# A depthwise 3x3 convolution of 64 channels: five of its six tap matmuls moved to ScalarE, GpSimd and VectorE

**Trace summary.** One profiled execution on the slowest core, in us unless ns is written; L12 is line 12 of the kernel. 1 busy time (PEld: TensorE's weight loads), 2 busy tenths in 40 slices (PEclk: granted clock), 3 DMA queues, 4 the chain that ended last, 5 costly groups with the idle time before them and its releaser, 6 DMA issues. The chain is left out here.

```text
span 3433.0 us, 46367 instructions
## 1 busy us (share of the span) xinstructions
PE 2959.7 (86%) x18268; PEld 1603.8 (47%) x18268; DVE 2187.3 (64%) x2328; ACT 2323.2 (68%) x2585; POOL 1004.7 (29%) x564
## 2 busy tenths in 40 slices
PE   3898886979999888788999989687999988969799
PEld 2444444435545445444554544543555444454355
DVE  5467666885428667687462957768635376677870
ACT  2877684468677777448777778644868777854584
POOL 0036103742005501473101630256300262026530
PEclk9999997989999999899999999988999999989899
DMA  2001583500110267440020037552002004845101
GB/s 68 22 1 52 143 223 103 159 10 0 65 38 1 66 172 199 126 118 10 0 94 8 0 106 187 172 148 71 5 17 85 1 5 138 195 155 159 28 0 56
DMA packets 137228, 274.97 MB, mean 80 GB/s; under 512 B 17139, under 2 KB 93622, under 8 KB 137014
## 3 DMA queue, kind: packets, MB, share of 16 engines
q1 hardware_dynamic: 137014, 272.01, 28.6%
HBM read 194.07 MB, written 77.88 MB: 79 GB/s over the span
## 5 line engine op out<-in xcount | busy, mean ns | idle before, releaser
L1495 DVE SCALAR_TENSOR_TENSOR work<-region,cols,work 128x768 f32<-128x768 f32 x288 | 373.4, 1297 | 54.6 <-ACT work L906 36.5
L687 POOL TENSOR_TENSOR region<-region 128x768 f32<-128x768 f32 x96 | 230.8, 2405 | 323.9 <-ACT region L865 317.6
L663 POOL TENSOR_TENSOR work<-work,region 128x768 f32<-128x768 f32 x96 | 173.8, 1810 | 468.0 <-ACT work L804 468.0
L1022 PE MATMUL psum<-region,m_fc 128*128 128x384 f32 x768 | 288.2, 499 | 10.3 <-ACT work L972 10.3
L1291 PE MATMUL psum<-work,m_fc 128*128 128x384 f32 x768 | 282.7, 492 | 0.0
L1430 DVE TENSOR_TENSOR psum<-work,psum 128x768 f32<-128x768 f32 x96 | 92.3, 962 | 274.6 <-PE psum L1105 271.7
L220 DVE SCALAR_TENSOR_TENSOR region<-region,cols 128x768 f32<-128x768 f32 x192 | 240.5, 1253 | 4.0
L972 ACT ACTIVATE work<-psum,cols 128x768 f32<-128x768 f32 x192 | 172.9, 900 | 92.1 <-PE psum L1022 87.3
L1022 PE MATMUL psum<-work,m_avg 128*128 128x384 f32 x576 | 220.0, 506 | 14.6 <-ACT work L827 7.2
L1022 PE MATMUL psum<-region,m_cen 128*128 128x384 f32 x384 | 163.4, 552 | 74.4 <-DVE region L1608 42.3
L1022 PEld LDWEIGHTS psum<-region,m_fc 128*128 128x128 f32 x768 | 146.5, 195 | 124.8 <-ACT work L972 33.8
(11 more groups left out here) (226 smaller groups left out, 7163.1 us busy)
## 6 DMA issues: line engine op xcount, KB each, us to landing
work<-scratch_cpe SPq DMA_DIRECT2D x192, 196.0 KB, 4.6
work<-scratch_dwc SPq DMA_DIRECT2D x192, 196.0 KB, 4.0
work<-scratch_lepe SPq DMA_DIRECT2D x192, 196.0 KB, 4.1
region<-in_tab_ch SPq DMA_DIRECT2D x48, 768.0 KB, 6.0
region<-in_x SPq DMA_DIRECT2D x48, 384.0 KB, 3.5
region<-in_tab_tok SPq DMA_DIRECT2D x48, 384.0 KB, 3.2
out<-work SPq DMA_DIRECT2D x48, 384.0 KB, 2.5
scratch_cpe<-region SPq DMA_DIRECT2D x44, 392.0 KB, 2.4
```

The source lines that it names most:

```text
L663: g.tensor_tensor(tile(2 + p), tile(p), flat(2, sweep_block(sweep, b)), ALU.mult).then_inc(c["du"], 1)
L687: g.tensor_tensor(chain_tile(conv, n, p), chain_tile(conv, n - 1, p), chain_tile(conv, n, p), ALU.add).then_inc(tap_done[n], 1)
L1022: last = pe.matmul(psum[:, bank + s, 0:HC], weights[:, :], moving(s), start=(n == 0), stop=(n == len(terms) - 1))
L1495: v.scalar_tensor_tensor(out=by_row(tile(acc + p)), in0=prow(k, b, *TAPS[n]), scalar=tap_weight(conv, TAPS[n]), in1=by_row(tile(acc + p)), ...
```

**Old kernel.**

| What | Value |
|---|---|
| time, median of 3 runs | 3434.09 us (3432.97 to 3434.94) |
| profiled execution: time / span | 3434.94 / 3433.0 us |
| mean granted clock of TensorE | 0.946 |
| busy: TensorE, ScalarE, VectorE, GpSimd | 86%, 68%, 64%, 29% |
| window 145 to 187 us: TensorE / ScalarE / VectorE / GpSimd busy | 42.00 / 34.48 / 0.00 / 0.00 us, clock 1.00 |
| convolution passes (line 1086), 128x384, 64 output columns | 1152, 190.78 us busy |
| four full-width passes 128x384 (two matmuls, line 1022), at 124.87 us | 1.46 us |
| ScalarE Silu of the gate, straight, 64x768 (line 764) | 896 ns |
| GpSimd sum of two 128x768 tiles (line 663) | 1810 ns |

**Task.**

```python
Cm = 64
xz = conv1x1(xin, in_proj_w)
xc, z = (xz[:, :Cm], xz[:, Cm:])
z = silu(z)
xc = conv_general_dilated(xc, conv_w, (1, 1), 'SAME', feature_group_count=Cm) + conv_b   # 3x3, depthwise
xc = silu(xc)
xh = xc.reshape(B, Cm, L)                              # row by row
xw = xc.transpose(0, 1, 3, 2).reshape(B, Cm, L)        # column by column
xs = stack([xh, xw, xh[..., ::-1], xw[..., ::-1]], axis=1)
...                                                    # dt, B, C from xs; four scans over xs
```

**Change tried.** Before, all six tap matmuls of a block ran on TensorE, in 64 output columns for each half of the block. After, ScalarE multiplies two taps (`first_terms`), GpSimd adds the two products (`first_sum`), VectorE adds three more taps (`scan_tap_stage`), and TensorE sums the two partition halves of that tile and adds the sixth tap, in two full-width matmuls for each half of the block. The Silus handle 768 columns in one instruction instead of two times 384, and read other banks of PSUM. The wait for the previous image's stores moves from `soft` to `first_terms`. Two scaled identities for another convolution are made in the setup and not used.

```diff
-        dwl1 = [mat(f"dwl1_{n}", CM) for n in range(6)]
+        dwl1 = mat("dwl1")
+        diag = {c: [mat(f"{c}_{n}") for n in range(9 - CHAIN)] for c in convs if c == "cpe2"}
...
+                def first_sum(b, p):
+                    g.wait_ge(b_first, done(i, b))
+                    g.wait_ge(b_second, done(i, b))
+                    g.wait_ge(b_taps[3], done(i, b - 2))
+                    g.tensor_tensor(tile(4 + p), tile(p), tile(2 + p), ALU.add).then_inc(b_taps[0], 1)
+
+                pipelined(g, NB, [(1, first_sum)])
...
             def conv_run(i):
                 def silu_u(b, p):
-                    if is_first(b):
-                        a.wait_ge(l0_out, done(i, NB - 1))
                     a.wait_ge(b_mm, done(i, b))
-                    turned = R[2][CM:P, 0:N].rearrange("p (w h) -> p h w", h=S)
-                    for s in range(2):
-                        made = psum[CM * s:CM * s + CM, 6 + p, 0:HC]
-                        bias = col("l1_cb", rows=slice(CM * s, CM * s + CM))
-                        a.activation(R[2][0:CM, ds(BLK * b + HC * s, HC)], made, ACT.Silu, bias=bias)
-                        last = a.activation(turned[:, ds(ROWS * b + HALF * s, HALF), :], made.rearrange("p (r w) -> p r w", w=S),
-                                            ACT.Silu, bias=bias)
-                    last.then_inc(b_act, 1)
-
-                return [(1, silu_u)]
+                    a.activation(halves(flat(2, b)[0:CM]), pair(2 * p)[0:CM], ACT.Silu, bias=col("l1_cb", rows=slice(0, CM)))
+                    turned = R[2][CM:P, 0:N].rearrange("p (w h) -> p h w", h=S)[:, ds(ROWS * b, ROWS), :]
+                    a.activation(turned.rearrange("p (a r) w -> p a r w", a=2), rows_of(pair(2 * p))[CM:P], ACT.Silu,
+                                 bias=col("l1_cb", rows=slice(CM, P))).then_inc(b_act, 1)
+
+                def first_terms(b, p):
+                    if isinstance(b, int) and b < 2:
+                        a.wait_ge(h_store[p], i * (8 * NB) + 16)
+                    a.wait_ge(a_act, done(i, following(b)))
+                    a.wait_ge(b_taps[0], done(i, b - 2))
+                    for n, signal_of in enumerate((b_first, b_second)):
+                        a.activation(by_row(tile(2 * n + p)), prow(3, b, *scan_tap(n)), ACT.Copy, scale=col("l1taps", n))\
+                            .then_inc(signal_of, 1)
+
+                return [(0, first_terms), (3, silu_u)]
...
                 def l1_conv(b, p):
-                    pe.wait_ge(a_act, done(i, following(b)))
+                    if isinstance(b, int) and b < 2:
+                        pe.wait_ge(a_act, done(i, NB - 1))
                     pe.wait_ge(b_act, done(i, b - 2))
-                    for n, weights in enumerate(dwl1):
-                        for s in range(2):
-                            last = pe.matmul(psum[CM * s:CM * s + CM, 6 + p, 0:HC], weights[:, :],
-                                             image_rows(3, b, *scan_tap(n))(s), start=(n == 0), stop=(n == 5))
-                    last.then_inc(b_mm, 1)
-                return [(1, l1_conv)]
+                    pe.wait_ge(b_taps[3], done(i, b))
+                    product(2 * p, [(dwl1, image_rows(3, b, *scan_tap(5))), (same_half, static(tile(6 + p)))])\
+                        .then_inc(b_mm, 1)
+                return [(3, l1_conv)]
...
-            for n, weights in enumerate(dwl1):
-                v.tensor_scalar(weights[:, :], same_half[:, 0:CM], col("l1taps", n), None, ALU.mult)
+            v.tensor_scalar(dwl1[:, :], same_half[:, :], col("l1taps", 5), None, ALU.mult)
...
+            def conv_run(i):
+                def scan_tap_stage(n):
+                    def stage(b, p):
+                        sofar = by_row(tile(4 + p))
+                        v.wait_ge(b_taps[n - 2], done(i, b))
+                        if n == 4:
+                            v.wait_ge(b_mm, done(i, b - 2))
+                        v.scalar_tensor_tensor(out=by_row(tile(6 + p)) if n == 4 else sofar,
+                                               in0=prow(3, b, *scan_tap(n)), scalar=col("l1taps", n), in1=sofar,
+                                               op0=ALU.mult, op1=ALU.add).then_inc(b_taps[n - 1], 1)
+                    return stage
+
+                return [(2, scan_tap_stage(n)) for n in (2, 3, 4)]
...
-            overlapped(v, NB, [(0, begin(0, False))])
+            overlapped(v, NB, [(0, begin(0, False)), (NB, conv_run(0))])
...
-                middle(i, [(16, begin(i + 1, True))])
+                middle(i, [(16, begin(i + 1, True)), (16 + NB, conv_run(i + 1))])
```

More of the change, by code:

```diff
@@ L249, in build @@
         a_act = signal("a_act", "a")
+        b_first = signal("b_first", "a")
+        b_second = signal("b_second", "a")
+        b_taps = [signal(f"b_taps{n}", "g" if n == 1 else "v") for n in range(1, 5)]
         b_mm = signal("b_mm", "p")
@@ L799, in soft @@
                         a.wait_ge(c["dt"], done(i, b))
-                        if sweep == 0 and b < 2:
-                            a.wait_ge(h_store[p], i * (8 * NB) + 16)
                         scanned(a, i, sweep, "decay", b, 2)
@@ L1351, in _ @@
             link(v.reduce_sum(col("Dsum"), cols[:, at["l1_D"]:at["l1_D"] + 4], mybir.AxisListType.X))
+            for conv in convs:
+                if conv in shifted:
+                    continue
+                for d, tap in zip(diag[conv], TAPS[CHAIN:]):
+                    v.tensor_scalar(d[:, :], ident[:, :], tap_weight(conv, tap), None, ALU.mult)
             link(v.tensor_tensor(shift_mask[:, :], ident[:, 0:32], ident[:, 32:64], ALU.add))
```

**Predicted.** ScalarE was taken to bound the scan-input stage at 4.35 us a block, 60.4 us an image: 8.5 us lost in the first image and 3.1 in each of three others, 18 us, giving 3452 us, range 3442 to 3472.

**Effect.** Slower: a run takes 0.89% more time than it did.

The changed kernel took 3465.18 us (median of 4 runs, 3455.39 to 3467.67) against 3433.53 us before: 31.7 us more, ratio 1.0089, interval 1.0067 to 1.0110. Slower was forecast, at 3452 us with a range of 3442 to 3472.

What follows compares the result with a forecast made beforehand.

Steps and rivals of the forecast that it cites:

- ScalarE replaces TensorE as the limit: In the scan-input stage, two tap copies and two Silus were to keep ScalarE busy 4.35 us a block, above TensorE's 2.7.
- VectorE and GpSimd fit below: In each block, VectorE's three taps at 3.1 us and GpSimd's sum at 1.8 were to stay under ScalarE's 4.35 us.
- The chain of the last block: At the stage's end: GpSimd 1.8, VectorE 3.1, TensorE 2.7, Silus 2.5, together 10.1 us, exposed because the scan waits.
- The sum for a stage: One image's scan-input stage: 50.3 us of ScalarE's work in order plus 10.1 for the last block, 60.4 us.
- The comparison for image 1: First image's scan-input stage: 60.4 us after the change against 51.9 before, so 8.5 us lost there.
- The saved TensorE time buys nothing: In the scan-input stage, TensorE's block falls from 3.87 to about 2.7 us, but the saving lies behind ScalarE.
- The strongest way to the other side: Scan-input stage: cheap turned Silu, hidden tap copies, ScalarE 3.6 us a block, ending near 3419 us; faster given 0.06.

**Why the prediction was right in direction and range, and where its sum was too small.**

**The main cause.** The stage that makes the scan's input, run four times, went from 57.3 to 66.2 us: 35.7 us in all, against 31.7 us measured for the whole kernel (the time outside the stages was 4 us shorter by these numbers; executions of one kernel lie up to 16 us apart, and no run shows a cause). TensorE, with six tap matmuls, needed 3.87 us a block. The change puts two engines above that: VectorE with 4.47 us for three taps, because one of the three meets GpSimd's sum and takes 2.46 instead of 1.02 us, and close behind it ScalarE with 4.32 us (two product copies 1.76, Silus 0.90 and 1.6). VectorE leads: it has no pause from its seventh tap of an image to its last, and the last Silu ends 5.45 us after that. With GpSimd's sum left out the stage was 63.0 us, which is what ScalarE's work adds up to. With one product left out on ScalarE it was 61.9; about 3.1 of these 4.3 us less came from GpSimd's sum, which then read one tile twice and took 1.47 instead of 1.80 us. With both left out it was 56.7 and the kernel 3421.3 us, 0.9971 of the time before. All three kernels leave the second product out of the result.

**ScalarE replaces TensorE as the limit, 4.35 us a block.** The size was right (4.32 measured), and so was that of the Silu that writes its columns turned: estimated at 1.6 us, measured 1.53 to 1.62. But ScalarE was only the second limit, close under VectorE's 4.47 us.

**VectorE and GpSimd fit below.** This step failed. It took 3.1 us for three taps by the median of like instructions, though the longest of them had taken 2.57 us, and only mentioned that VectorE might be slowed beside GpSimd. Measured: about 4.47 us in each of nine blocks, 43.49 us for ten without a pause, and TensorE waiting for VectorE ten times in a stage. Without GpSimd's sum all 144 taps took 1.01 to 1.02 us.

**The chain of the last block, 10.1 us.** Mis-sized. From the end of ScalarE's last product copies (185.69 us) to the last Silu (199.48 us) it was 13.8 us in image 1 and 12.8 to 14.0 in the others, since VectorE was behind when the last products came. Without GpSimd's sum this part shrank to 10.5 us in all four.

**The sum for a stage, 60.4 us.** Too small by 5.8 us on the mean of the four images. In image 1, 3.7 us came from the end, as just told, and 2.5 from before it, mostly because ScalarE waited 0.92 and 1.30 us for the last two gate matmuls and 0.93 us for the first block of the convolution, which the sum left out; about 1 us was gained back by product copies of 1.76 us a pair, where 1.85 had been taken. **The comparison for image 1** used the wrong mark: 51.9 us from the second-last gate block, where 57.3 is right. So a loss of 8.5 us was put on image 1 and 3.1 on each other, 18 us; measured were 9.3, 7.8, 9.6 and 9.0. For image 1 the two errors nearly cancel; for the others they don't, and the loss of the stages was twice the forecast. That the forecast came as near as it did is in part luck: with the right mark the same sum would have given 3.1 us on each image and 3446 us, 19 below the measured time. That the total stayed in the range owes something to the range's upper side, which was left for just this kind of slowing, and to the time outside the stages, which came out 4 us shorter.

**The saved TensorE time buys nothing.** Nearly right. With the sixth tap's matmuls issued a second time, so that TensorE had as much to do as before, the pace stayed nearly as it was, but a stage took 2.8 us more and the kernel 13.8 us. About 2.1 us of it lay between the last tap and the last Silu (7.57 us against 5.45). ScalarE's wait for the first block grew too, from 0.93 to 2.47 us. Slow passes are a part of that wait: the first four passes of that block, after a pause of 2.81 us, took 2.93 us at a granted clock of about 0.5, later ones 1.45 at 1.00.

**The strongest way to the other side** asked for ScalarE at 3.6 us a block, through a turned Silu that costs little more than the straight one. It did not come; and 3.6 on ScalarE alone would not have been enough: with 3.5 us there (one product left out), and GpSimd at work, the kernel was still 1.0034 of before.

**What to carry to other kernels.**

Before work is moved from a full engine to idle ones, add up a block's work on each engine that receives some, with durations taken where its neighbours run as they will, and not by the median: a VectorE tap with two SBUF inputs cost 1.02 us alone and 2.46 us beside a GpSimd sum. When two engines stand within a few per cent of each other (4.32 and 4.47 us here), relieving one shows only a part of what relieving both does (3.2 us a stage for VectorE by leaving out the sum, an estimated 1.2 for ScalarE by leaving out a product, 9.5 for both), so test them in a table of two by two. And when an experiment takes work off one engine, check that the instructions of the others still take as long: a GpSimd sum that was pointed at one tile twice became 0.33 us shorter, and each tap that met it as much. In a stage with a barrier behind it, count the start and the last block's way through all engines, and check that both kernels are measured between the same marks.

**What the hardware showed that was not expected.**

- VectorE and GpSimd hold each other up: a tap that met a sum went from 1.02 to 2.46 us, and the sum from 1.80 to 2.4 us. All 36 such taps ended 0.81 to 0.82 us after their sum, whether the sum took 1.80 or 2.59 us. With GpSimd's sum gone the spread of 144 taps was 10 ns.
- A GpSimd sum of two 128x768 tiles took 1.80 us, and 1.47 us when both inputs were the same tile.
- A Silu of ScalarE that writes 64x768 turned (elements 384 bytes apart) took 1.60 us where the straight one took 0.90. The extra time grows with the columns: 0.70 us for 768, 0.35 us for 384 (0.93 against 0.58 us).
